# Twelve groups of filler products taken out of a transformer kernel, and its order of steps made anew

### What does this kernel compute?

```python
def _L0_attn_ref(x, qkv_w, qkv_b, proj_w, proj_b):     # stage A: 16 heads of 8, all keys
    qkv = x @ qkv_w.T + qkv_b
    qkv = qkv.reshape(B, N, 3, H, D).transpose(2, 0, 3, 1, 4)
    q, k, v = (qkv[0], qkv[1], qkv[2])
    q = jnp.concatenate([_apply_rope(q[..., :ROPE_DIM]), q[..., ROPE_DIM:]], axis=-1)
    k = jnp.concatenate([_apply_rope(k[..., :ROPE_DIM]), k[..., ROPE_DIM:]], axis=-1)
    attn = jax.nn.softmax(jnp.einsum('bhnd,bhmd->bhnm', q, k) * scale, axis=-1)
    out = jnp.einsum('bhnm,bhmd->bhnd', attn, v).transpose(0, 2, 1, 3).reshape(B, N, C)
    return out @ proj_w.T + proj_b
...
def attention(x, c_attn_w, c_proj_w):                  # stage B: the same heads, causal
    q, k, v = jnp.split(x @ c_attn_w, 3, axis=-1)
...
    att = jnp.einsum('bhqd,bhkd->bhqk', q, k) / jnp.sqrt(jnp.asarray(hd, x.dtype))
    att = jax.nn.softmax(jnp.where(causal, att, -jnp.inf), axis=-1)
    y = jnp.einsum('bhqk,bhkd->bhqd', att, v)
    return y.transpose(0, 2, 1, 3).reshape(b, t, c) @ c_proj_w

def moe_mlp(x, router_w, w1, w2):                      # stage M: 8 experts of 256, top 2
    probs = jax.nn.softmax(xf @ router_w, axis=-1)
    rw, sel = jax.lax.top_k(probs, K)
    rw = rw / rw.sum(axis=-1, keepdims=True)
    h = jax.nn.gelu(jnp.einsum('nc,ecf->enf', xf, w1e), approximate=False)
    y_all = jnp.einsum('enf,efc->nec', h, w2e)
    y_sel = jnp.take_along_axis(y_all, sel[:, :, None], axis=1)
    return (y_sel * rw[:, :, None]).sum(axis=1)
...
x = _layernorm(x + _L0_attn_ref(x, ...), axis=-1)
y = x + attention(layernorm(x, ln1_w), c_attn_w, c_proj_w)
y = y + moe_mlp(layernorm(y, ln2_w), router_w, w1, w2)
x = _layernorm(x + y, axis=-1)
```

### Which lines change?

ORDER is the only thing that differs. All twelve `W busy` steps (72 products) are gone. The other steps are the same ones in another order: in unit 0 of A the exponentials begin after six of the eight maxima instead of after the maxima of unit 1 are half done, and the first M block is in the middle of B unit 1 and 2: `M up 0 0` to `M up 0 2` and `M tanh 0` stand between `B exp 1 7` and `B exp 2 0`, `M up 0 3`, `M tanh 1` and `M up 1 0` between `B exp 3 2` and `B exp 3 3`, the other M steps of Gelu after `B exp 3 7`. Before, the first step of M that uses Gelu stood behind `B exp 3 7`.

```diff
 ORDER = """
-A in 0 | W vals 0 | W busy 0 | W load 0 | A pack 0 | W load 1 | W split 0 | A pack 1 | W split 1 | A split 0
-W vals 1 | W wide 0 | W busy 1 | A split 1 | A xpb 0 | A qk 0 0 | A in 1 | A qk 0 1 | A in 2 | A qk 1 0 | A qk 1 1
-A v 0 | W split 2 | A in 3 | W bias 0 | A max 0 0 | A max 0 1 | A max 0 2 | A v 1 | A max 0 3 | A max 0 4 | A max 0 5
-A max 0 6 | A max 0 7 | A xpb 1 | A max 1 0 | A qk 2 0 | A qk 2 1 | W load 2 | W busy 2 | A mt 0 0 | A max 1 1
-W busy 3 | A mt 0 1 | W vals 2 | A max 1 2 | A max 1 3 | W busy 4 | W load 3 | W busy 5 | A exp 0 0 | A max 1 4
-A exp 0 1 | A max 1 5 | A v 2 | A exp 0 2 | A max 1 6 | A qk 3 0 | A exp 0 3 | A exp 0 4 | W load 4 | A max 1 7
-A xpb 2 | W busy 6 | A pack 2 | A qk 3 1 | A exp 0 5 | A max 2 0 | A pv 0 0 | A mt 1 0 | A exp 0 6 | A max 2 1
...
-B exp 0 2 | B exp 0 3 | A z 2 | B max 1 6 | B in 2 | B pv 0 0 | B exp 0 4 | B exp 0 5 | B max 1 7 | B qk 2 | B pv 0 1
-B mt 1 0 | B exp 0 6 | B exp 0 7 | A ut 3 | W busy 7 | B v 1 | B v 2 | A ot 3 | B pv 0 2 | B pv 0 3 | B exp 1 0
-B exp 1 1 | B max 2 0 | B exp 1 2 | B max 2 1 | B exp 1 3 | B max 2 2 | B exp 1 4 | B exp 1 5 | B pack 3 | A proj 3
-B pv 1 0 | B max 2 3 | B exp 1 6 | B ut 0 | W busy 8 | W busy 9 | A z 3 | B exp 1 7 | B max 2 4 | B in 3 | B pv 1 1
-B max 2 5 | B qk 3 | B max 2 6 | B max 2 7 | W split 3 | W busy 10 | B pv 1 2 | B pv 1 3 | B mt 2 0 | B ut 1
-W split 4 | B ot 0 | B max 3 0 | B v 3 | B exp 2 0 | B max 3 1 | B ot 1 | B exp 2 1 | B max 3 2 | B exp 2 2
-B max 3 3 | B exp 2 3 | B exp 2 4 | B max 3 4 | B exp 2 5 | B max 3 5 | B max 3 6 | B mt 3 0 | B pv 2 0 | B max 3 7
-B exp 2 6 | B exp 2 7 | B proj 0 | B pv 2 1 | B mt 3 1 | B exp 3 0 | B exp 3 1 | B pv 2 2 | B pv 2 3 | B exp 3 2
-B exp 3 3 | B z 0 | B ut 2 | B exp 3 4 | B proj 1 | B exp 3 5 | M in 0 | B pv 3 0 | B exp 3 6 | B exp 3 7 | B pv 3 1
-M logits 0 | M up 0 0 | M up 0 1 | M rank 0 | M route 0 | M tanh 0 | B z 1 | M up 0 2 | B pv 3 2 | M turn 0 | B pv 3 3
-M gate 0 0 | M gate 0 1 | M in 1 | W busy 11 | M cut 0 0 | M gate 0 2 | B ut 3 | M cut 0 1 | M cut 0 2 | M up 0 3
-B ot 2 | M up 1 0 | M logits 1 | M tanh 1 | M gate 0 3 | M rank 1 | M route 1 | M down 0 0 | M up 1 1 | M down 0 1
-B proj 2 | M down 0 2 | M turn 1 | B ot 3 | M cut 1 0 | M gate 1 0 | B z 2 | M gate 1 1 | M cut 1 1 | M down 0 3
-B proj 3 | M in 2 | M up 1 2 | M up 1 3 | M gate 1 2 | M gate 1 3 | M down 1 0 | M rank 2 | M route 2 | M logits 2
-M cut 1 2 | M up 2 0 | M down 1 1 | M tanh 2 | B z 3 | M up 2 1 | M down 1 2 | M turn 2 | M in 3 | M gate 2 0
-M gate 2 1 | M cut 2 0 | M cut 2 1 | M down 1 3 | M proj 0 | M up 2 2 | M up 2 3 | M logits 3 | M gate 2 2 | M cut 2 2
-M gate 2 3 | M up 3 0 | M up 3 1 | M down 2 0 | M down 2 1 | M rank 3 | M tanh 3 | M route 3 | M proj 1 | M down 2 2
...
+W vals 0 | W split 0 | W load 0 | A in 0 | W split 1 | A qk 0 0 | W load 1 | A qk 0 1 | A in 1 | A in 2 | W vals 1
+W split 2 | W bias 0 | A v 0 | A pack 0 | A qk 1 0 | A v 1 | A qk 1 1 | A in 3 | A max 0 0 | A max 0 1 | A max 0 2
+A max 0 3 | A qk 2 0 | A max 0 4 | A max 0 5 | A pack 1 | A mt 0 0 | A v 2 | A qk 2 1 | A exp 0 0 | A exp 0 1
+A max 0 6 | A max 0 7 | W vals 2 | A max 1 0 | A exp 0 2 | A v 3 | A mt 0 1 | A max 1 1 | A exp 0 3 | A max 1 2
+A max 1 3 | A pv 0 0 | W load 2 | A exp 0 4 | A max 1 4 | W vals 3 | A pv 0 1 | A exp 0 5 | A max 1 5 | A exp 0 6
+A max 1 6 | A pv 0 2 | A pack 2 | W wide 0 | A max 1 7 | A split 0 | A exp 0 7 | A qk 3 0 | A max 2 0 | A mt 1 0
+A qk 3 1 | A pv 0 3 | A split 1 | A max 2 1 | A exp 1 0 | A max 2 2 | A xpb 0 | A exp 1 1 | A ut 0 | A exp 1 2
+A max 2 3 | A exp 1 3 | W load 3 | A exp 1 4 | A max 2 4 | A pack 3 | A ot 0 | A max 2 5 | A split 2 | A max 2 6
...
+B qk 2 | A pv 3 3 | B exp 0 2 | B max 1 3 | B exp 0 3 | B max 1 4 | B exp 0 4 | B max 1 5 | A ut 3 | B max 1 6
+B max 1 7 | W split 3 | B exp 0 5 | A ot 3 | B pv 0 0 | B exp 0 6 | B pack 2 | B pv 0 1 | B mt 1 0 | B exp 0 7
+B max 2 0 | A proj 3 | B pv 0 2 | B pv 0 3 | B exp 1 0 | B exp 1 1 | B ut 0 | B exp 1 2 | B max 2 1 | A z 3 | B v 1
+B v 2 | B ot 0 | B max 2 2 | B exp 1 3 | B max 2 3 | B proj 0 | B pack 3 | B exp 1 4 | B exp 1 5 | B pv 1 0
+B exp 1 6 | B max 2 4 | B z 0 | B in 3 | B pv 1 1 | B exp 1 7 | B max 2 5 | M in 0 | B qk 3 | B max 2 6 | M up 0 0
+M logits 0 | W split 4 | B max 2 7 | M up 0 1 | M up 0 2 | M rank 0 | B max 3 0 | B max 3 1 | B mt 2 0 | M tanh 0
+M route 0 | B pv 1 2 | B pv 1 3 | B max 3 2 | B ut 1 | B exp 2 0 | B max 3 3 | B exp 2 1 | M turn 0 | B ot 1
+B max 3 4 | B exp 2 2 | B exp 2 3 | B v 3 | B proj 1 | B mt 3 0 | B pv 2 0 | B exp 2 4 | B max 3 5 | B exp 2 5
+M gate 0 0 | B exp 2 6 | B pv 2 1 | B exp 2 7 | B z 1 | B max 3 6 | B exp 3 0 | B max 3 7 | M in 1 | B pv 2 2
+M cut 0 0 | B pv 2 3 | M gate 0 1 | B exp 3 1 | B exp 3 2 | B ut 2 | M rank 1 | M logits 1 | M gate 0 2 | M route 1
+M cut 0 1 | M up 0 3 | M tanh 1 | M cut 0 2 | B ot 2 | M up 1 0 | M down 0 0 | M down 0 1 | B proj 2 | B mt 3 1
+M turn 1 | B pv 3 0 | M gate 0 3 | B z 2 | B exp 3 3 | M down 0 2 | B exp 3 4 | M gate 1 0 | B exp 3 5 | M in 2
+M cut 1 0 | M down 0 3 | B exp 3 6 | B exp 3 7 | B pv 3 1 | M rank 2 | B pv 3 2 | M logits 2 | M up 1 1 | M tanh 2
+M up 1 2 | M route 2 | M gate 1 1 | M gate 1 2 | B pv 3 3 | M cut 1 1 | M turn 2 | M up 1 3 | B ut 3 | M down 1 0
+M cut 1 2 | B ot 3 | M proj 0 | M up 2 0 | B proj 3 | M gate 1 3 | M gate 2 0 | B z 3 | M gate 2 1 | M up 2 1
+M down 1 1 | M down 1 2 | M in 3 | M down 1 3 | M logits 3 | M rank 3 | M route 3 | M end 0 | M cut 2 0 | M cut 2 1
+M tanh 3 | M up 2 2 | M up 2 3 | M cut 2 2 | M proj 1 | M up 3 0 | M gate 2 2 | M gate 2 3 | M turn 3 | M up 3 1
+M down 2 0 | M down 2 1 | M gate 3 0 | M cut 3 0 | M cut 3 1 | M gate 3 1 | M gate 3 2 | M gate 3 3 | M down 2 2
...
 """
```

More of the change, by code:

```diff
@@ L50 @@
-A exp 0 1 | A max 1 5 | A v 2 | A exp 0 2 | A max 1 6 | A qk 3 0 | A exp 0 3 | A exp 0 4 | W load 4 | A max 1 7
-A xpb 2 | W busy 6 | A pack 2 | A qk 3 1 | A exp 0 5 | A max 2 0 | A pv 0 0 | A mt 1 0 | A exp 0 6 | A max 2 1
-A max 2 2 | A pv 0 1 | A exp 0 7 | A max 2 3 | A pv 0 2 | A max 2 4 | A pack 3 | A exp 1 0 | A max 2 5 | A pv 0 3
-A exp 1 1 | A max 2 6 | W load 5 | W load 6 | A exp 1 2 | A split 2 | A exp 1 3 | A max 2 7 | A ut 0 | A exp 1 4
-A v 3 | A mt 2 0 | A max 3 0 | A ot 0 | A exp 1 5 | A max 3 1 | A pv 1 0 | A max 3 2 | A exp 1 6 | A max 3 3
@@ L55 @@
[L55 to L59, removed]
@@ L60 @@
-A exp 3 4 | A pv 3 1 | B mt 0 0 | W load 9 | A exp 3 5 | B max 1 0 | A xpb 3 | B max 1 1 | A exp 3 6 | B max 1 2
-B max 1 3 | B exp 0 0 | A proj 2 | A exp 3 7 | B pack 2 | A pv 3 2 | B exp 0 1 | B max 1 4 | B max 1 5 | A pv 3 3
-B exp 0 2 | B exp 0 3 | A z 2 | B max 1 6 | B in 2 | B pv 0 0 | B exp 0 4 | B exp 0 5 | B max 1 7 | B qk 2 | B pv 0 1
-B mt 1 0 | B exp 0 6 | B exp 0 7 | A ut 3 | W busy 7 | B v 1 | B v 2 | A ot 3 | B pv 0 2 | B pv 0 3 | B exp 1 0
-B exp 1 1 | B max 2 0 | B exp 1 2 | B max 2 1 | B exp 1 3 | B max 2 2 | B exp 1 4 | B exp 1 5 | B pack 3 | A proj 3
@@ L75 @@
-B proj 3 | M in 2 | M up 1 2 | M up 1 3 | M gate 1 2 | M gate 1 3 | M down 1 0 | M rank 2 | M route 2 | M logits 2
-M cut 1 2 | M up 2 0 | M down 1 1 | M tanh 2 | B z 3 | M up 2 1 | M down 1 2 | M turn 2 | M in 3 | M gate 2 0
-M gate 2 1 | M cut 2 0 | M cut 2 1 | M down 1 3 | M proj 0 | M up 2 2 | M up 2 3 | M logits 3 | M gate 2 2 | M cut 2 2
-M gate 2 3 | M up 3 0 | M up 3 1 | M down 2 0 | M down 2 1 | M rank 3 | M tanh 3 | M route 3 | M proj 1 | M down 2 2
-M turn 3 | M gate 3 0 | M gate 3 1 | M gate 3 2 | M end 0 | M cut 3 0 | M end 1 | M cut 3 1 | M down 2 3 | M up 3 2
@@ L80 @@
-M up 3 3 | M down 3 0 | M gate 3 3 | M proj 2 | M down 3 1 | M down 3 2 | M down 3 3 | M end 2 | M proj 3 | M end 3
+W vals 0 | W split 0 | W load 0 | A in 0 | W split 1 | A qk 0 0 | W load 1 | A qk 0 1 | A in 1 | A in 2 | W vals 1
+W split 2 | W bias 0 | A v 0 | A pack 0 | A qk 1 0 | A v 1 | A qk 1 1 | A in 3 | A max 0 0 | A max 0 1 | A max 0 2
+A max 0 3 | A qk 2 0 | A max 0 4 | A max 0 5 | A pack 1 | A mt 0 0 | A v 2 | A qk 2 1 | A exp 0 0 | A exp 0 1
+A max 0 6 | A max 0 7 | W vals 2 | A max 1 0 | A exp 0 2 | A v 3 | A mt 0 1 | A max 1 1 | A exp 0 3 | A max 1 2
@@ new lines @@
+A max 1 3 | A pv 0 0 | W load 2 | A exp 0 4 | A max 1 4 | W vals 3 | A pv 0 1 | A exp 0 5 | A max 1 5 | A exp 0 6
+A max 1 6 | A pv 0 2 | A pack 2 | W wide 0 | A max 1 7 | A split 0 | A exp 0 7 | A qk 3 0 | A max 2 0 | A mt 1 0
+A qk 3 1 | A pv 0 3 | A split 1 | A max 2 1 | A exp 1 0 | A max 2 2 | A xpb 0 | A exp 1 1 | A ut 0 | A exp 1 2
+A max 2 3 | A exp 1 3 | W load 3 | A exp 1 4 | A max 2 4 | A pack 3 | A ot 0 | A max 2 5 | A split 2 | A max 2 6
+W load 4 | A pv 1 0 | A split 3 | A exp 1 5 | A max 2 7 | A proj 0 | A exp 1 6 | A pv 1 1 | A max 3 0 | A mt 2 0
@@ new lines @@
+A exp 1 7 | A max 3 1 | W load 5 | A pv 1 2 | A pv 1 3 | A z 0 | A exp 2 0 | W load 6 | A max 3 2 | A exp 2 1 | A ut 1
+B in 0 | A exp 2 2 | A max 3 3 | A max 3 4 | A ot 1 | A xpb 1 | W load 7 | A exp 2 3 | B v 0 | A proj 1 | B qk 0
```

(10 more changed lines are left out.)

### Where does the old version spend its time?

How to read it: one execution, slowest core, us unless ns; L and a number is a source line. 1 busy time by engine, 2 the same in 40 slices (tenths; PEclk the granted TensorE clock), 3 DMA queues, 4 the chain that set the end, 5 groups by cost and what they waited for, 6 DMA issues and landing times.

```text
span 191.7 us, 4646 instructions; the slowest of 8 cores (187.5 to 191.7 us)
## 1 busy us (share of the span) xinstructions
PE 170.0 (89%) x1857; PEld 107.5 (56%) x1857; DVE 152.7 (80%) x291; ACT 113.5 (59%) x182; POOL 92.0 (48%) x119
## 2 busy tenths in 40 slices
PE   8764699798998699999999989999999999998980
PEld 5551355443444354445646544566887887886860
DVE  7699999799989477797388999764868897986753
ACT  3230016668796535968784896998745755855400
POOL 6069526280050600037479278891571970953611
PEclk9997579999999957999999999999999999999998
DMA  5632305216200200520200200000000000000020
GB/s 128 153 99 56 110 1 134 65 56 140 57 5 0 87 0 0 142 55 3 84 3 0 89 2 4 1 3 0 3 0 0 5 0 3 0 0 2 18 68 27
DMA packets 12080, 7.69 MB, mean 40 GB/s; under 512 B 1929, under 2 KB 11914, under 8 KB 12058
## 3 DMA queue, kind: packets, MB, share of 16 engines
q1 hardware_dynamic: 11770, 7.06, 13.6%
q10 hardware_dynamic: 288, 0.33, 0.8%
HBM read 3.65 MB, written 0.52 MB: 22 GB/s over the span
## 4 chain that ended last, share of the span: by engine, by line
PE 51%; DVE 27%; ACT 10%; issue 7%; DMA 3%; POOLq 0%; POOL 0%; ACTq 0%; DVEq 0%
PE psum L582 13%; DVE mx L865 12%; PE psum L702 10%; PE psum L686 5%; ACT pt L543 5%; PE psum L660 5%; PE psum L656 4%; DMA pt<-in_w_a 3%; DVE hid L921 3%; PE psum L726 2%; DVE rot L847 2%; PE psum L711 2%; PE psum L773 2%; PE psum L587 2%; PE psum L755 2%
## 5 line engine op out<-in xcount | busy, mean ns | idle before, releaser
L543 ACT ACTIVATE pt<-psum 128x1024 f32<-128x1024 f32 (+1 forms) x64 | 55.8, 917 | 12.7 <-PE psum L686 12.6
L865 DVE TENSOR_REDUCE mx<-psum 128x4 bf16<-128x1024 f32 x32 | 37.1, 1218 | 2.3 <-PE psum L656 2.2
L868 DVE TENSOR_REDUCE mx<-psum 128x6 bf16<-128x768 f32 x32 | 29.4, 954 | 8.8 <-PE psum L660 8.6
L656 PE MATMUL psum<-qk 31*128 31x256 f16 (+1 forms) x256 | 23.3, 277 | 8.8 <-DVE mx L865 2.4
L484 POOL TENSOR_TENSOR cuts<-hid,cuts 128x1024 f16<-128x1024 f32 x11 | 23.3, 2134 | 16.0 <-ACT cuts L568 16.0
L463 POOL TENSOR_SCALAR_AFFINE_SELECT pt<-pt 128x512 f32<-128x512 f32 x32 | 20.2, 642 | 21.7 <-ACT pt L543 21.1
L702 PE MATMUL psum<-pt,v 128*32 128x256 f32 (+1 forms) x512 | 30.1, 358 | 0.1
L469 POOL TENSOR_TENSOR rstd<-ve,halfc 128x2 f32<-128x2 f32 (+1 forms) x12 | 9.8, 816 | 34.4 <-DVE ve L888 20.0
L921 DVE TENSOR_TENSOR hid<-hid,psum 128x1024 f32<-128x1024 f32 x16 | 19.0, 1216 | 6.0 <-ACT hid L559 3.8
L582 PE MATMUL psum<-xs,w1s 128*128 128x256 f16 x192 | 22.6, 273 | 0.0
L686 PE MATMUL psum<-qk 32*128 32x256 f16 (+1 forms) x256 | 19.6, 263 | 1.2 <-DVE mx L865 0.7
(11 more groups left out here) (115 smaller groups left out, 261.8 us busy)
## 6 DMA issues: line engine op xcount, KB each, us to landing
qk<-qs SPq DMA_DIRECT2D x24, 128.0 KB, 2.2
hid<-in_w SPq DMA_DIRECT2D x8, 128.0 KB, 2.7
w2s<-in_w SPq DMA_DIRECT2D x8, 128.0 KB, 2.8
xin<-in_x SPq DMA_DIRECT2D x4, 128.0 KB, 5.0
out<-z SPq DMA_DIRECT2D x4, 128.0 KB, 1.8
ropes<-in_rope SPq DMA_DIRECT2D x1, 256.0 KB, 4.6
pt<-in_w_a ACTq DMA_DIRECT2D x1, 192.0 KB, 5.8
pt<-in_w_b SPq DMA_DIRECT2D x1, 192.0 KB, 3.5
```

The lines of the kernel that those rows point to most:

```text
L543: act.activation(pt[pt_at[at] % PT_SLOTS][:, :, 0:n], src, ACT.Exp, scale=SCALE).then_inc(a_free, 1)
L656: last = pe.matmul(ps[:, to:to + keys], qk[u][g:g + DATA, q, 0, qt * P:(qt + 1) * P], qk[u][g:g + DATA, q, 1, 0:keys], start=s == "A" or q ...
L865: dve.tensor_reduce(mx[u][:, 1:3, heads], ps[:, :].rearrange("p (h t n) -> p t h n", t=TILES, h=2), AX.X, ALU.max).then_inc(d_free, 1)
L868: dve.tensor_reduce(mx[u][:, :, heads], blocks, AX.X, ALU.max).then_inc(d_free, 1)
```

### How long did it take before?

| | |
|---|---|
| time, median of 3 runs | 190.87 us (190.67 to 190.92) |
| span of the profiled core (core 2) | 191.7 us |
| spans of the eight cores | 187.5 to 191.7 us |
| mean granted clock of the eight cores | 0.949 to 0.968 |
| busy: TensorE, VectorE, ScalarE, GpSimd | 170.0 (89%), 152.7 (80%), 113.5 (59%), 92.0 (48%) us |

### What did the forecast say?

The prediction took TensorE to bound the kernel nearly everywhere behind 34 us, and VectorE from 20 to 30 us. Fillers, earlier exponentials and table loads summed to 190.9 - 3.5 - 2 + 2 = 187.4 us, range 183.8 to 192.0.

### Faster or slower?

The edit cost 4.3% of the run time.

The changed kernel took 199.56 us (median of 4 runs, 198.78 to 200.93) against 190.89 us before: a ratio of 1.0428, 95% interval 1.0387 to 1.0470. In the runs that list their cores, the time is the longest span of the eight plus about 1.7 us (199.64 and 197.9 us in the profiled one), so one slow core is enough to set it.

The account below looks back on a forecast made before the run.

Parts of the forecast that it names:

- the strongest way to a slower kernel: All four added table loads on the path, clock at 0.67 for ten microseconds: 5.1 + 3.3 us against 5.5 gained, 193.8 us.
- no change: the same 3.4 us lost as before: TensorE's clock without fillers: a lull like that of 60 to 80 us may recur, counted as the same 3.4 us loss.
- The first exponentials among the first maxima bring 2 us.: Early exponentials and products move into TensorE's room at 20 to 30 us, space for some 20 to 30 products: 2 us gained.
- 3.5 us of fillers come off.: Four stretches of the 72 removed filler products stood on the chain that ended last: 3.5 us gained.
- 2 us of the 5.1 us of table loads count.: ScalarE's four more exponential/Gelu table loads take 5.1 us; TensorE has experts' products meanwhile, so 2 us lost.

### Why was the prediction wrong?

The prediction was 187.4 us with a range to 192.0; the kernel took 199.56 us, against 190.9 before. The main cause is in two parts of about equal size. The trace of every core splits at the last copy of the first attention's results: what lies ahead of it is here the early part, what lies behind it the late part. The late part took 105.0 us on every core before and 108.3 to 109.6 us after, 4.4 us more on the median core. VectorE was held up in it beside GpSimd, and TensorE paused and lost its clock. The rest of the 8.7 us, 4.3 us by difference, is in the early part of the slowest core, where the new order needs TensorE's full clock and does not get it; on the median core of the timed runs the early part grew by 3.8 us (an estimate from the spans, 187.9 and 196.1 us, less the late parts).

- **The late part, which no step of the prediction had, nor the strongest way to a slower kernel that it named: two engines that hold each other up stood at nothing in its sum.** The new order puts the ranking of the first routing beside GpSimd's splitting of the second expert weights. One VectorE operation of 0.17 us then took 3.90 us, as long as GpSimd's 4.08 us subtraction lasted; the row maxima behind it came late, TensorE paused, and its clock fell to 0.50 behind the pause. With the splitting step alone moved behind the routing the operation took 0.17 us again, the late part 105.9 to 106.0 us on all eight cores instead of 109.4 (median), and the kernel 197.17 us. That shows the collision to be worth some 3.4 us, pause and dip together. How much of it is the dip is less certain. With nineteen filler steps in the new order the clock stayed up, the collision stayed too, and the late part was 108.0 to 108.6 us: 2.1 to 2.7 us for the blocked operation and about 1 us for the dip. With twelve filler steps, the cores of one run that kept their clock took 108.5 us and those that lost it 110.3 to 110.4: 1.8 us for the dip. The Trainium skill, page "SBUF — State Buffer", section "Who interferes with whom", says that a VectorE instruction with two SBUF inputs contends with a GpSimd instruction that reads SBUF, and that the one that starts second blocks until the other is done. The trace agrees: both inputs of the 3.90 us operation are in SBUF, while beside the same subtraction the old order had row maxima out of PSUM at their usual 0.9 us.

- **The 0.9 us of the late part that are left.** The traces have a second collision of the same kind, in the routing of the last unit: two VectorE operations of 0.17 us took 1.79 and 1.75 us beside two GpSimd subtractions, and TensorE waited 1.06 us for the gates behind them. It stands on the chain that ended last, it is there on all eight cores of the new order and stays with the splitting step moved, and the old order does not have it (0.45 us at most). Its size fits the 0.9 us; no run moved it, so this part is argued and not shown.

- **The clock, counted as "no change: the same 3.4 us lost as before".** This step failed. The 3.4 us are what a lull from 60 to 80 us lost (clocks of 0.88 and 0.78); over the whole span of 191.7 us a mean clock of 0.952 is a loss of 9.2 us, and the 0.895 of the new kernel's slowest core over 197.9 us one of 20.8. It is not the missing fillers by themselves: with their products taken out of the old order the clock fell too (0.931 to 0.953) and the kernel got 1.0 us faster, because the low clock lay between 20 and 40 us, where TensorE had room: VectorE was busy for 10.00 us of the first ten, TensorE for 6.22. The new order starts the exponentials and the products behind them in just that stretch, and on most cores goes on to a second dip: from 50 to 60 us TensorE was busy for 10.00 us at 0.50 on the slowest core and got through 86 products, against 132 in the same window before. Without fillers the old order's early part had a median of 82.3 us, the new order's 86.3 us. With the first seven filler steps put back in the new order it came down to 83.8 and 84.6 us, in two kernels. The early part follows its own clock from core to core: over the 24 cores of the three filler-free kernels that share it, it took 83.3 to 83.4 us at a clock of 0.88, 84.7 to 86.0 at 0.84 and 89.9 to 90.1 at 0.77 and 0.75. That the clock makes the time, and not a pause that comes before both, is argued from this and from the fillers, which won back about 2 of the 4 us. At the one clock that both filler-free orders reached, 0.88, the new early part is only about 1 us behind the old one (82.0 to 83.9 us).

- **"The first exponentials among the first maxima bring 2 us."** No run shows this gain. The room was misread to begin with: in the stretch from 20 to 30 us, whose 60 products were taken as a sign of room, TensorE was busy for 8.42 us of ten at a clock of 0.67, so 1.6 us were free. With seven filler steps ahead of the landmark in the new order, the one core in each of two runs that kept its clock (0.98 in the early part) took 80.7 and 80.4 us there, against some 81.0 us for the best core of the kernel before in 34 timed runs. So at nearly full clock the new early part is at best half a microsecond shorter, and where the clock is low it is longer. Work moved into a stretch where TensorE runs slowly is paid at that stretch's price.

- **"3.5 us of fillers come off."** The direction was right, the size was off: 1.0 us with the products alone taken out (ratio 0.9946). Four stretches of them stood on the chain that ended last, but taking them out also lowered the clock, and what follows a product there may have had other things to wait for. The 1.0 us is the sum of these, and no run separates them.

- **"2 us of the 5.1 us of table loads count."** The count of loads was right, six against two, 1.28 us each; it had no price that can be measured. With Gelu and Tanh replaced by Copy and all five later loads gone, the kernel took 199.84 us and the late part was no shorter. The Trainium skill, page "ScalarE: Activation LUTs", section "What ACT_TABLE_LOAD costs", adds a drain of about 1.38 us to each load; here it did not show, for a load that followed an operation ending at 144.02 us started at 144.03 us, and the next exponential started at 145.33 us.

- **The strongest way to the slower side**, 193.8 us, was named as a clock of 0.67 for ten microseconds with all table loads on the path. The clock was the right half; but the low clock came for most of 20 to 60 us.

Not settled: the early loss could not be undone. With nineteen filler steps the clocks were 0.954 to 0.982 and the early part still took 83.1 to 88.8 us, for the fillers cost TensorE time of their own: with the clock at 1.00 throughout, twelve filler steps ahead of the landmark gave 83.1 us, where seven gave 80.4. With seven and the splitting step moved the kernel took 195.9 us, its cores spreading from 186.6 to 193.8 us. Why the clock falls on some cores of one program and not on others, no run here shows. Nor was a kernel run that starts the exponentials late and is otherwise the new one; two kernels that joined the early part of one order to the late part of the other each lost time at the join itself.

### What carries over to other kernels?

Before moving a step of GpSimd or VectorE, list what the other of the two does at that moment. Here VectorE operations of 0.17 us with two SBUF inputs lasted until the GpSimd subtraction beside them was done, three times over (3.90, 1.79 and 1.75 us), and what it costs the kernel is read at what stands behind it in VectorE's order. Filler products are worth what TensorE does next at the clock they keep: ask in which stretch the low clock falls and whether TensorE bounds it, and look at all cores, since the slowest sets the time. When parts of a new order are tried in an old one, compare a stretch behind a landmark on every core; in both kernels of that kind here the join added a loss of its own.

### What did the runs show that was not expected?

In the kernel before, the late part hardly differs between the cores, while the early part of the same run does by 4 us: 105.0 to 105.1 us against 82.5 to 86.7 us. So the early part is where this kernel gets its spread. It is not so in every order: with the products of the fillers taken out of the old order, five cores took 104.6 to 104.7 us for the late part and two 106.9 and 107.3.

Leaving out all fillers of the old order lowered the clock and the time together (0.931 to 0.953, 190.75 us), and nineteen filler steps in the new order raised the clock to 0.954 to 0.982 at 199.76 us. The mean clock of a core alone says nothing about its time.
